# Looking up one more table by one-hot matmuls in a DLRM tower, and giving VectorE back most first compares

## The chip, the cores and the metric

One core of a Trainium2 chip runs the whole program. The metric is the device time of one execution in microseconds (us). TensorE is called PE, its weight loads PEld, VectorE DVE, ScalarE ACT, GpSimd POOL, and the queue that starts most DMAs SP.

## What is computed

```python
e = jnp.stack([tbl_0[ids[:, 0]], ..., tbl_25[ids[:, 25]]], axis=1)
all_emb = jnp.concatenate([bottom_output[:, None, :], e], axis=1)   # (512, 27, 128)
gram = jnp.einsum('bfd,bgd->bfg', all_emb, all_emb)
z = gram[:, _TRIU_I, _TRIU_J]                                       # 351 pairs
h = jnp.concatenate([z, r_bottom_output], axis=1)
h = jnp.maximum(h @ W_top1 + b_top1, 0.0)                           # 479 x 512
h = jnp.maximum(h @ W_top2 + b_top2, 0.0)                           # 512 x 256
y = h @ W_top3                                                      # 256 x 1
```

There are 512 samples and 26 tables of 128 columns. The tables differ in length: one has 125000 rows, others 12500, 1250 or 1000. Everything is float32.

## The kernel before

A sample's row of a table reaches the chip in one of two ways.

**Gathered.** 13 tables (`GATHERED`) are read with indirect DMAs that POOL issues one after the other, one for each table and each tile of 128 samples (`TILES` is 4): 52 in all, L328. The rows lie with samples on the partitions, so PE transposes each block of 128x128 (step "turn", L626) and ACT copies the result into `emb` (L420). Four tables make a group (`GROUPS`), so that 13 tables make three turns of four transposes and one turn of a single one for each tile.

**Looked up.** The 13 tables in `LOOKED_UP` are short. Each is loaded whole into `raw` (SP, a ring of four, L276) with 8 chunks of rows in a table of 1000 rows and 10 in one of 1250 (`LONG`). ACT rounds the table to `hi` (L345), and DVE computes the rest, `lo = raw - hi`, in two halves (L485). ACT also writes `far`, the difference between each id and the partition's first row (L359). A chunk's one-hot matrix is one compare of `far` with the chunk's number, 125x512, on DVE (L498). For the tables for which `by_act` holds, ACT makes the first chunk's matrix in two operations (L384 and L389) and DVE makes one compare fewer. PE then multiplies each chunk of `hi` and of `lo` by its one-hot matrix and sums in PSUM (L588, step "look"). `by_act` holds for the long tables and for those with `paired(j)`, the second of two neighbours whose results ACT copies together into `emb` (L400).

The last two looked-up tables go through step "part" (L614): the same products, in two halves of 256 samples. The first half runs before the interaction starts, and the second is interleaved with the first tile's interaction.

Then come, for each tile of 128 samples, the interaction ("gram", L649, 256 small matmuls, cut by ACT at L429 and DVE at L508), the pairs (L515 to L523 on DVE, "pairs" on PE at L657) and the dense layers ("bottom" L674, "l1" L683, "l2" L693, "l3" L703).

`work_order()` writes out one list of steps by hand, and every engine walks it in that order and does its own share of each step. The dictionary `behind` says which turn stands behind which look. A gram step of tile t waits until the last turn of that tile is copied into `emb` (`emb_turned` against `TURNS`). The two PSUM banks called `ring` are shared by "turn", "pairs", "l2" and "l3" in the order of the list. The one-hot matrices have four buffers (`OH_RING`), `hi` and `lo` two (`HL_RING`).

Of the kernel before, what the change touches and what calls it, by code (L numbers as in the profile page):

```python
# [12 lines left out]
B = 512  # L13
# [3 lines left out]
LANES = 128  # L17
TILES = B // LANES
# [4 lines left out]
U = LANES // Q  # L23


LOOKED_UP = [1, 2, 4, 8, 16, 17, 12, 18, 20, 13, 21, 24, 25]
LONG = [8, 12, 13]
NL = len(LOOKED_UP)
GATHERED = [i for i in range(TABLES) if i not in LOOKED_UP]
NG = len(GATHERED)  # L30
# [33 lines left out]
LOOK = 4  # L64
# [13 lines left out]
FIRST = 4  # L78
# [3 lines left out]
def slot_of(j):  # L82
    return NG + j
# [3 lines left out]
    return KCS[1] if LOOKED_UP[j] in LONG else KCS[0]  # L87


def base_column(j):  # L90

    return 1 if LOOKED_UP[j] in LONG else 0


def work_order():

    order = []

    behind = {2: (0, 0), 3: (0, 1), 4: (0, 2), 5: (0, 3), 6: (1, 0), 7: (1, 1), 8: (1, 2), 9: (1, 3), 10: (2, 0)}
    order += [("compare", 0, 0)]  # L100
    for j in range(NL - 2):
        order += [("compare", j + 1, 0), ("look", j, 0)]
        if j in behind:
            order.append(("turn", *behind[j]))


    order += [("compare", NL - 1, 0), ("part", NL - 2, 0), ("part", NL - 2, 1), ("part", NL - 1, 0), ("part", NL - 1, 1),
              ("turn", 2, 1),
              ("gram", 0, 0), ("part", NL - 2, 2), ("gram", 0, 1), ("part", NL - 2, 3),
              ("gram", 0, 2), ("part", NL - 1, 2), ("turn", 2, 2), ("gram", 0, 3), ("part", NL - 1, 3),  # L110
              ("turn", 2, 3), ("bottom", 0, 0), ("bottom", 0, 1), ("gram", 1, 0), ("turn", 3, 0), ("bottom", 1, 0),
              ("gram", 1, 1), ("pairs", 0, 0), ("gram", 1, 2), ("l1", 0, 0), ("l1", 0, 1), ("gram", 1, 3),
              ("l1", 0, 2), ("l1", 0, 3), ("turn", 3, 1), ("bottom", 1, 1),
              ("gram", 2, 0), ("l2", 0, 0), ("gram", 2, 1), ("l2", 0, 1), ("pairs", 1, 0), ("bottom", 2, 0),
              ("gram", 2, 2), ("l1", 1, 0), ("l1", 1, 1), ("gram", 2, 3), ("l1", 1, 2), ("l1", 1, 3), ("turn", 3, 2), ("bottom", 2, 1),
              ("turn", 3, 3),
# [5 lines left out]
    return order  # L122
# [19 lines left out]
def look_bank(j):  # L142

    return (j - NL + 2) % LOOK
# [11 lines left out]

def paired(j):

    return j > 0 and (NL - 1 - j) % 2 == 0


def by_act(j):

    return LOOKED_UP[j] in LONG or paired(j)


def act_made(j):

    return sum(by_act(i) for i in range(j + 1))


def turn_count(t, g):
# [4 lines left out]
def tower(nc, bottom, ids, ids_t, ids_16, tables, w1, b1, w2, b2, w3, out):  # L177
    ctx = ExitStack()
    with ctx:
# [3 lines left out]
        def sem(name):  # L183
            return ctx.enter_context(nc.semaphore(name))
# [7 lines left out]
        gram = sb("gram", [128, 2, NF, U])  # L192
# [9 lines left out]
        emb = sb("emb", [128, TILES, LANES, FP])  # L202
# [7 lines left out]
        ident = sb("ident", [128, 128])  # L210
# [8 lines left out]
        acc = ctx.enter_context(nc.psum_tensor("acc", [128, GPS + TOP, 512], F32))  # L219
# [12 lines left out]
        row_ready = sem("row_ready")  # L232
        hi_ready = sem("hi_ready")
        lo_ready = sem("lo_ready")
        idb_in = [sem(f"idb_in{k}") for k in range((NL - FIRST + 1) // 2)]
        idt_in = sem("idt_in")
        idt_zero = sem("idt_zero")
        idt_ready = sem("idt_ready")
# [12 lines left out]
        emb_look = sem("emb_look")  # L251
# [19 lines left out]
        @block.sync  # L271
        def _(sp):
            def load_rows(j, c0, c1, landed):
                table = tables[LOOKED_UP[j]].rearrange("(p k) d -> p (k d)", k=chunks(j))
                for p0, p1 in ((0, SPREAD), (SPREAD, KP)):
                    sp.dma_start(raw[p0:p1, j % RAW_RING, c0 * D:c1 * D],  # L276
                                 table[p0:p1, c0 * D:c1 * D]).then_inc(landed, 16)

            def load_ids(k):
                a, b = FIRST + 2 * k, min(FIRST + 2 * k + 2, NL)  # L280
                sp.dma_start(ids_b[:, a - FIRST:b - FIRST, :].rearrange("p j b -> p (j b)"),
                             ids_16[a:b, :].rearrange("j b -> (j b)").unsqueeze(0).broadcast_to([128, (b - a) * B])
                             ).then_inc(idb_in[k], 16)

            sp.dma_start(idt_i[:], ids_t).then_inc(idt_in, 16)
            load_rows(0, 0, chunks(0) // 2, first_raw_in)
            load_rows(0, chunks(0) // 2, chunks(0), raw_in[0])
            load_rows(1, 0, chunks(1), raw_in[1])
            load_rows(2, 0, chunks(2), raw_in[2])
            load_rows(3, 0, chunks(3), raw_in[3])  # L290
            sp.wait_ge(idt_stored, 16)
            load_ids(0)
            for j in range(RAW_RING, NL):

                sp.wait_ge(lo_ready, 2 * (j - RAW_RING + 1))
# [38 lines left out]
        def _(act):  # L334
# [32 lines left out]
            for step, t, part in ORDER:  # L367
                if step == "compare":
# [10 lines left out]
                    if by_act(t):  # L379
# [6 lines left out]
                        n = 2 * t  # L386
# [6 lines left out]
                elif step == "look":  # L393
                    if t + HL_RING < NL:
                        split(t + HL_RING)
                    n = 2 if paired(t) else 1
                    if paired(t) or t == 0:
                        first, b = slot_of(t - n + 1), look_bank(t - n + 1)
                        act.wait_ge(oh_used, 2 * (t + 1))
                        nc.scalar.copy(emb[:, :, :, first:first + n],  # L400
                                       acc[:, b:b + n, :].rearrange("d j (t p) -> d t p j", t=TILES)
                                       ).then_inc(emb_look, n)
                    if t == NL // 2:
                        act.wait_ge(bot_in, 16)
                        nc.scalar.copy(emb[:, :, :, NF - 1].rearrange("d t (u q) -> d t q u", q=Q),
# [1 line left out]
                elif step == "part":  # L407
                    samples, half = divmod(part, 2)
                    if (t, half) == (NL - 1, 1):
                        first, b = slot_of(NL - 2), part_bank(NL - 2, samples)  # L410
# [4 lines left out]
                elif step == "turn":  # L415
                    act.wait_ge(turned, turn_count(t, part))
                    b = bank(step, t, part)
                    slots = GROUPS[part]
                    n = len(slots)
# [12 lines left out]
                elif step == "pairs":  # L432
# [3 lines left out]
                    b = bank(step, t)  # L436
# [15 lines left out]
                elif step == "l2":  # L452
# [4 lines left out]
                    b = bank(step, t, part)  # L457
# [3 lines left out]
                elif step == "l3":  # L461
                    b = bank(step, t)
# [70 lines left out]
        def _(pe):  # L533
# [16 lines left out]

            def warm(count):
                for n in range(count):
                    nc.tensor.matmul(acc[:, look_bank(0), 0:LANES], ident[:], ident[:], start=True, stop=True)

            pe.wait_ge(ident_set, 1)
            warm(WARM_UP)
# [1 line left out]
            for step, t, part in ORDER:  # L558
                b = bank(step, t, part) if step in ("turn", "pairs", "l2", "l3") else None
                if step == "compare":  # L560
# [5 lines left out]
                    for n in range(FIRST):  # L566
                        nc.tensor.matmul(acc[:, spread_bank(n), :], pick[:, n:n + 1].broadcast_to([128, 128]), idt[:],
                                         start=True, stop=True).then_inc(ids_spread, 1)
                    warm(WARM_ON)
                elif step == "look":  # L570
                    if t >= LOOK:

                        pe.wait_ge(emb_look, t - LOOK + (1 if paired(t - LOOK) or t == LOOK else 2))
                    for half in range(2):
                        n = 2 * t + half
                        pe.wait_ge(oh_dve, n + 1)
                        pe.wait_ge(hi_ready, n + 1)
                        for part_of in (hi, lo):
# [3 lines left out]
                            for i in range(each):  # L582

                                k = (i + 1) % each if half == 0 and by_act(t) else i
                                c = each * half + k
                                if part_of is hi and c == 0 and by_act(t):
# [3 lines left out]
                                                      start=(half == 0 and i == 0 and part_of is hi),  # L590
                                                      stop=(half == 1 and i == each - 1 and part_of is lo))
                        mm.then_inc(oh_used, 1)
                elif step == "part":

                    samples, half = divmod(part, 2)
                    b = part_bank(t, samples)
# [3 lines left out]
                    n = 2 * t + half  # L600
# [4 lines left out]
                    for part_of in (hi, lo):  # L605
                        if samples == 0 and part_of is lo:
                            pe.wait_ge(lo_ready, n + 1)
                        for i in range(each):

                            k = (i + 1) % each if half == 0 and by_act(t) else i  # L610
                            c = each * half + k
                            if samples == 0 and part_of is hi and c == 0 and by_act(t):
# [3 lines left out]
                                                  start=(half == 0 and i == 0 and part_of is hi),  # L616
# [12 lines left out]
                elif step == "gram":  # L629
# [7 lines left out]
                    n = UNITS * t + unit  # L637
# [111 lines left out]
```

## Time and profile before

| | |
|---|---|
| median of 3 runs | 112.22 us (112.04 to 113.11) |
| the profiled execution | 113.11 us |
| its span in the trace | 111.3 us |
| PE busy | 102.7 us, 92% |
| DVE busy | 67.5 us, 61% |
| ACT busy | 62.0 us, 56% |
| POOL busy | 55.9 us, 50% |

The profiled execution took 1.8 us more than its span; this is what lies around the span. A busy share is an average over the whole span. Up to 58 us the tables are looked up, and behind that the interaction and the dense layers run, with other engines in demand. The share of each stage has to be read from the slices and from the timelines. Matmuls overlap in the records, so the distance between the starts of two groups tells how long a group really takes.

### The profile page before, as it was taken

What the parts mean: (1) busy time and instruction counts of PE and PEld (TensorE: products, weight loads), DVE (VectorE), ACT (ScalarE), POOL (GpSimd) and SP (SyncE); (2) the same over time, 40 slices, a digit from 0 to 9 for tenths busy, and PEclk for the clock granted to TensorE, in tenths of its full rate; (3) what the DMA queues carried; (4) which work ended last, traced back from release to release, by engine and by line L of the source; (5) the groups of instructions that cost most, each with busy time, mean ns of one, the idle gap of its engine ahead of it and who ended that gap; (6) DMA issues with size and microseconds to landing.
All of it is one profiled execution on the core that took longest, in us unless ns stands there. A gap on an engine that the chain in (4) does not pass through costs nothing.

```text
span 111.3 us, 3670 instructions
## 1 busy us (share of the span) xinstructions
PE 102.7 (92%) x1562; PEld 87.2 (78%) x1562; DVE 67.5 (61%) x151; ACT 62.0 (56%) x105; POOL 55.9 (50%) x59
## 2 busy tenths in 40 slices
PE   4999999999999999899958999976999989999992
PEld 4767778887888887788947889865999978997970
DVE  3599999999999989999980006400910550082010
ACT  5535996992894899986573124242343246234331
POOL 2777787777777777777777777740000000000000
PEclk9999999999999999999999999999999999999999
DMA  2989999999999999999961212220000000000000
GB/s 73 286 243 233 198 236 211 235 228 221 204 223 236 208 229 231 229 198 226 239 175 47 53 53 53 68 56 0 6 6 0 6 6 0 6 9 0 0 0 0
DMA packets 6369, 13.72 MB, mean 123 GB/s; under 512 B 1984, under 2 KB 2640, under 8 KB 6354
## 3 DMA queue, kind: packets, MB, share of 16 engines
q1 hardware_dynamic: 4520, 10.02, 39.6%
q0 software_dynamic: 1664, 3.41, 13.5%
q8 instruction: 12, 0.20, 0.7%
q10 hardware_dynamic: 170, 0.07, 0.3%
q14 instruction: 3, 0.02, 0.1%
HBM read 13.48 MB, written 0.02 MB: 121 GB/s over the span
## 4 chain that ended last, share of the span: by engine, by line
PE 49%; POOL 24%; issue 12%; DMA 9%; ACT 3%; ACTq 0%
POOL rows L328 24%; PE acc L683 11%; PE acc L649 10%; DMA rows<-tbl,ids_sb 7%; PE ring L693 7%; PE acc L614 6%; PE acc L588 6%; PE acc L674 3%; PE ring L626 3%; PE ring L703 2%; DMA ids_sb<-ids 2%; PE ring L657 1%; ACT emb L400 1%; ACT onehot L389 1%; ACT away L384 0%
## 5 line engine op out<-in xcount | busy, mean ns | idle before, releaser
L328 POOL DMA_INDIRECT rows<-tbl,ids_sb x52 | 55.2, 1061 | 17.2 <-issue 15.5
L498 DVE TENSOR_SCALAR onehot<-far 125x512 fp32r<-125x512 f32 x102 | 38.2, 434 | 1.9 <-ACT far L359 1.9
L588 PE MATMUL acc<-onehot,hi 125*128 125x512 f32 x94 | 26.2, 404 | 0.2 <-DVE onehot L498 0.2
L588 PE MATMUL acc<-onehot,lo 125*128 125x512 f32 x94 | 25.0, 390 | 0.0
L508 DVE COPY gram<-acc 128x432 f32<-128x432 f32 x4 | 3.7, 922 | 29.8 <-PE acc L649 29.8
L588 PEld LDWEIGHTS acc<-onehot,lo 125*128 125x128 f32 x94 | 17.7, 188 | 3.8
L588 PEld LDWEIGHTS acc<-onehot,hi 125*128 125x128 f32 x94 | 16.7, 188 | 4.8 <-DVE onehot L498 1.7
L345 ACT CAST hi<-raw 125x1024 fp32r<-125x1024 f32 (+1 forms) x12 | 13.3, 1105 | 11.3 <-DMA raw<-tbl 6.8
L485 DVE TENSOR_TENSOR lo<-raw,hi 125x512 fp32r<-125x512 f32 (+1 forms) x26 | 18.4, 710 | 0.0
L649 PE MATMUL acc<-emb 128*27 128x27 f32 x1024 | 12.9, 192 | 2.7 <-issue 2.7
L649 PEld LDWEIGHTS acc<-emb 128*27 128x27 f32 x1024 | 10.9, 104 | 5.1 <-issue 3.5
L450 ACT ACTIVATE h<-acc,b_sb 128x128 f32<-128x128 f32 x16 | 5.0, 364 | 14.4 <-PE acc L683 14.4
L683 PE MATMUL acc<-zt,w1z 117*128 117x128 f32 x96 | 12.6, 283 | 0.0
L683 PEld LDWEIGHTS acc<-zt,w1z 117*128 117x128 f32 x96 | 11.2, 191 | 0.4 <-ACT zt L437 0.2
L420 ACT COPY emb<-ring 128x512 f32<-128x512 f32 (+1 forms) x16 | 8.6, 544 | 3.5 <-PE ring L626 3.5
L626 PE MATMUL ring<-ident,rows 128*128 128x128 f32 x52 | 8.4, 275 | 0.5 <-DMA rows<-tbl,ids_sb 0.4
L693 PE MATMUL ring<-h,w_sb 128*128 128x128 f32 x64 | 8.7, 282 | 0.1
L693 PEld LDWEIGHTS ring<-h,w_sb 128*128 128x128 f32 x64 | 7.7, 191 | 0.4 <-ACT h L450 0.3
L626 PEld LDWEIGHTS ring<-ident,rows 128*128 128x128 f32 x52 | 6.2, 141 | 2.0 <-issue 1.3
L400 ACT COPY emb<-acc 128x1024 f32<-128x1024 f32 (+1 forms) x6 | 7.2, 1197 | 0.0
L614 PE MATMUL acc<-onehot,hi 125*128 125x256 f32 x32 | 5.9, 301 | 1.2 <-ACT onehot L389 1.2
L359 ACT ACTIVATE far<-ids_b,neg_row 125x512 f32<-125x512 int16 x9 | 6.4, 712 | 0.0
(41 smaller groups left out, 77.9 us busy)
## 6 DMA issues: line engine op xcount, KB each, us to landing
raw<-tbl SPq DMA_DIRECT2D x9, 448.0 KB
raw<-tbl SPq DMA_DIRECT2D x3, 560.0 KB
ids_b<-ids SPq DMA_DIRECT2D x4, 256.0 KB, 10.6
rows<-tbl,ids_sb POOLq DMA_INDIRECT x52, 8.3
w1z<-w SPq DMA_DIRECT2D x1, 702.0 KB
w_sb<-w SPq DMA_DIRECT2D x1, 512.0 KB
raw<-tbl SPq DMA_DIRECT2D x9, 52.0 KB
raw<-tbl SPq DMA_DIRECT2D x2, 224.0 KB
```

The costliest lines, as they stand in the source:

```text
L328: nc.gpsimd.indirect_dma_start(out=rows[:, t, slot, :], out_offset=None, in_=tables[table], in_offset=bass.IndirectOffsetOnAxis(ap=ids_sb[ ...
L345: nc.scalar.copy(hi[:, j % HL_RING, 0:chunks(j) * D], raw[:, j % RAW_RING, 0:chunks(j) * D]).then_inc(hi_ready, 2)
L400: nc.scalar.copy(emb[:, :, :, first:first + n], acc[:, b:b + n, :].rearrange("d j (t p) -> d t p j", t=TILES)).then_inc(emb_look, n)
L420: nc.scalar.copy(emb[:, t, :, slots[0]:slots[0] + n], ring[:, b, 0:n * LANES].rearrange("d (p f) -> d p f", f=n)).then_inc(emb_turned, 1)
L485: nc.vector.tensor_tensor(lo[:, t % HL_RING, start:end], raw[:, t % RAW_RING, start:end], hi[:, t % HL_RING, start:end].bitcast(F32), ALU. ...
L498: ins = nc.vector.tensor_scalar(onehot[:, n % OH_RING, k, :], far[:, t % FAR_RING, :], float(c), None, ALU.is_equal)
L588: mm = nc.tensor.matmul(acc[:, look_bank(t), :], part_of[:, t % HL_RING, c * D:(c + 1) * D], onehot[:, n % OH_RING, k, :], start=(half == ...
L614: mm = nc.tensor.matmul(acc[:, b, 0:PART], part_of[:, t % HL_RING, c * D:(c + 1) * D], onehot[:, n % OH_RING, k, samples * PART:(samples + ...
L626: mm = nc.tensor.transpose(turn[:, :, n], rows[:, t, slot, :], ident[:])
L649: mm = nc.tensor.matmul(acc[QP * q:QP * q + NF, gram_bank(t, unit), k * NF:(k + 1) * NF], one, one, start=True, stop=True)
L683: mm = nc.tensor.matmul(acc[:, top_bank(2 * t + half), m * LANES:(m + 1) * LANES], w1z[:, c, part * 128:(part + 1) * 128], zt[:, t % 2, c, :],
L693: mm = nc.tensor.matmul(ring[:, b, 0:LANES], w2_sb[:, k, part * 128:(part + 1) * 128], h1[:, t % 2, k, :], start=(k == 0), stop=(k == M1 - 1))
```

## The change

Table 15 (1250 rows) moves from the gathered to the looked-up tables, in the last place but one of `LOOKED_UP`, and becomes a long one. So 14 tables are looked up and 12 gathered, with 48 gathers in place of 52 and three full turns for each tile. `by_act` now holds for long tables only, four in place of eight, and `paired(j)` for odd j. The turns are set at other places of the list: (2, 0) and (2, 1) stand together ahead of the first gram, tile 3's turns come earlier, and the turns of a single table are gone.

```diff
-LOOKED_UP = [1, 2, 4, 8, 16, 17, 12, 18, 20, 13, 21, 24, 25]
-LONG = [8, 12, 13]
+LOOKED_UP = [1, 2, 4, 8, 16, 17, 12, 18, 20, 13, 21, 24, 15, 25]
+LONG = [8, 12, 13, 15]
...
+def by_act(j):
+    return LOOKED_UP[j] in LONG
...
-    behind = {2: (0, 0), 3: (0, 1), 4: (0, 2), 5: (0, 3), 6: (1, 0), 7: (1, 1), 8: (1, 2), 9: (1, 3), 10: (2, 0)}
+    behind = {2: (0, 0), 3: (0, 1), 4: (0, 2), 6: (1, 0), 7: (1, 1), 9: (1, 2)}
...
 def paired(j):
 
-    return j > 0 and (NL - 1 - j) % 2 == 0
-
-
-def by_act(j):
-
-    return LOOKED_UP[j] in LONG or paired(j)
...
+    return j % 2 == 1
...
-                    n = 2 if paired(t) else 1
-                    if paired(t) or t == 0:
-                        first, b = slot_of(t - n + 1), look_bank(t - n + 1)
+                    if paired(t):
+                        first, b = slot_of(t - 1), look_bank(t - 1)
                         act.wait_ge(oh_used, 2 * (t + 1))
...
-                        pe.wait_ge(emb_look, t - LOOK + (1 if paired(t - LOOK) or t == LOOK else 2))
+                        pe.wait_ge(emb_look, (t - LOOK) // 2 * 2 + 2)
```

DVE, the third looked-up table (j = 2), which is short, and the first half of the fourth, which is long. A group of compares (`onehot<-far`) stands ahead of each half's subtraction. Before:

```order
L498 TENSOR_SCALAR onehot<-far 125x512 x3
L485 TENSOR_TENSOR lo<-raw,hi 125x512
L498 TENSOR_SCALAR onehot<-far 125x512 x4
L485 TENSOR_TENSOR lo<-raw,hi 125x512
L498 TENSOR_SCALAR onehot<-far 125x512 x4
L485 TENSOR_TENSOR lo<-raw,hi 125x640
```

Changed:

```order
L494 TENSOR_SCALAR onehot<-far 125x512 x4
L481 TENSOR_TENSOR lo<-raw,hi 125x512
L494 TENSOR_SCALAR onehot<-far 125x512 x4
L481 TENSOR_TENSOR lo<-raw,hi 125x512
L494 TENSOR_SCALAR onehot<-far 125x512 x4
L481 TENSOR_TENSOR lo<-raw,hi 125x640
```

The third table has eight compares on DVE where it had seven; the long one keeps its nine, since ACT still makes its first.

PE, from the first part step up to the first gram (`acc<-emb`). Before:

```order
L614 MATMUL acc<-onehot,hi 128x256 x4
L614 MATMUL acc<-onehot,lo 128x256 x4
L614 MATMUL acc<-onehot,hi 128x256 x4
L614 MATMUL acc<-onehot,lo 128x256 x4
L614 MATMUL acc<-onehot,hi 128x256 x4
L614 MATMUL acc<-onehot,lo 128x256 x4
L614 MATMUL acc<-onehot,hi 128x256 x4
L614 MATMUL acc<-onehot,lo 128x256 x4
L626 MATMUL ring<-ident,rows 128x128 x4
L649 MATMUL acc<-emb 27x27 x32
```

Changed:

```order
L610 MATMUL acc<-onehot,hi 128x256 x5
L610 MATMUL acc<-onehot,lo 128x256 x5
L610 MATMUL acc<-onehot,hi 128x256 x5
L610 MATMUL acc<-onehot,lo 128x256 x5
L610 MATMUL acc<-onehot,hi 128x256 x4
L610 MATMUL acc<-onehot,lo 128x256 x4
L610 MATMUL acc<-onehot,hi 128x256 x4
L610 MATMUL acc<-onehot,lo 128x256 x4
L622 MATMUL ring<-ident,rows 128x128 x8
L645 MATMUL acc<-emb 27x27 x32
```

The first of the two parted tables is now a long one, and eight transposes stand between the parts and the first gram where four stood.

PE, between the last two l1 groups of tile 1 (`acc<-zt,w1z`) and tile 3's first gram. Before:

```order
L683 MATMUL acc<-zt,w1z 128x128 x6
L626 MATMUL ring<-ident,rows 128x128 x4
L674 MATMUL acc<-bot,w1b 128x128 x2
L626 MATMUL ring<-ident,rows 128x128
L649 MATMUL acc<-emb 27x27 x32
```

Changed:

```order
L679 MATMUL acc<-zt,w1z 128x128 x6
L670 MATMUL acc<-bot,w1b 128x128 x2
L645 MATMUL acc<-emb 27x27 x32
```

Both turns are gone from here: tile 3 has no fourth turn, and its third stands ahead of tile 2's first gram.

## Rows read from the trace of the kernel before

**Rows 1.** The page: busy share in 40 slices of the span (tenths).

```profile
PE   4999999999999999899958999976999989999992
...
DVE  3599999999999989999980006400910550082010
```

**Rows 2.** The page: lines in the chain that ended last.

```profile
POOL rows L328 24%; PE acc L683 11%; PE acc L649 10%; DMA rows<-tbl,ids_sb 7%; PE ring L693 7%; PE acc L614 6%; PE acc L588 6%; PE acc L674 3%; PE ring L626 3%; PE ring L703 2%; DMA ids_sb<-ids 2%; PE ring L657 1%; ACT emb L400 1%; ACT onehot L389 1%; ACT away L384 0%
```

**Rows 3.** Groups by form: busy us, mean ns, idle before.

```profile
L498 DVE TENSOR_SCALAR onehot<-far 125x512 fp32r<-125x512 f32 x102 | 38.2, 434 | 1.9 <-ACT far L359 1.9
...
L485 DVE TENSOR_TENSOR lo<-raw,hi 125x640 fp32r<-125x640 f32 x6 | 4.9, 814 | 0.0
```

**Rows 4.** Timeline of DVE: start, us, what, idle before.

```profile
4.75 1.52 DVE L498 TENSOR_SCALAR onehot<-far 125x512 fp32r<-125x512 f32 x4 [1.34 <-ACT far L359]
...
8.85 1.48 DVE L498 TENSOR_SCALAR onehot<-far 125x512 fp32r<-125x512 f32 x4
...
12.92 1.14 DVE L498 TENSOR_SCALAR onehot<-far 125x512 fp32r<-125x512 f32 x3
...
16.57 1.54 DVE L498 TENSOR_SCALAR onehot<-far 125x512 fp32r<-125x512 f32 x4
...
21.24 1.09 DVE L498 TENSOR_SCALAR onehot<-far 125x512 fp32r<-125x512 f32 x3
...
41.92 1.51 DVE L498 TENSOR_SCALAR onehot<-far 125x512 fp32r<-125x512 f32 x4 [0.56 <-ACT far L359]
...
57.35 0.67 DVE L485 TENSOR_TENSOR lo<-raw,hi 125x512 fp32r<-125x512 f32 x1
```

**Rows 5.** Timeline of PE, up to the first gram.

```profile
14.40 1.07 PE L588 MATMUL acc<-onehot,hi 125*128 125x512 f32 x4
15.31 1.07 PE L588 MATMUL acc<-onehot,lo 125*128 125x512 f32 x4
...
44.98 0.63 PE L626 MATMUL ring<-ident,rows 128*128 128x128 f32 x4 [0.38 <-DMA rows<-tbl,ids_sb]
...
53.78 0.60 PE L626 MATMUL ring<-ident,rows 128*128 128x128 f32 x4
54.13 0.72 PE L614 MATMUL acc<-onehot,hi 125*128 125x256 f32 x4
54.69 0.64 PE L614 MATMUL acc<-onehot,lo 125*128 125x256 f32 x4
55.17 0.64 PE L614 MATMUL acc<-onehot,hi 125*128 125x256 f32 x4
...
57.88 0.39 PE L614 MATMUL acc<-onehot,hi 125*128 125x256 f32 x1 [1.23 <-ACT onehot L389]
...
59.54 0.60 PE L626 MATMUL ring<-ident,rows 128*128 128x128 f32 x4
60.46 0.89 PE L649 MATMUL acc<-emb 128*27 128x27 f32 x64 [0.32 <-issue]
```

**Rows 6.** Timeline of PE, tile 1's last gram and the start of tile 3's first.

```profile
77.49 0.25 PE L649 MATMUL acc<-emb 128*27 128x27 f32 x6 [1.01 <-issue]
...
89.57 0.27 PE L626 MATMUL ring<-ident,rows 128*128 128x128 f32 x1
90.38 0.73 PE L649 MATMUL acc<-emb 128*27 128x27 f32 x64 [0.54 <-issue]
```

**Rows 7.** Busy us by engine in DVE's lookup stretch; PE clock, DMA share, GB/s.

```profile
4.75:58.02 53.27, 51.32 (x244) 41.16 (x243) 52.72 (x128) 41.56 (x58) 41.69 (x39) 1.00 1.01 224
```

**Rows 8.** The gathers' line: duration ns, first and last start; us to landing.

```profile
L328 POOL DMA_INDIRECT rows<-tbl,ids_sb x52: 940/1088/1360, 3.1 to 72.9; - x52
...
DMA to landing us min/median/max: 2.7/8.3/8.9
```

**Rows 9.** Timeline of ACT: table casts that waited.

```profile
28.24 1.27 ACT L345 CAST hi<-raw 125x1280 fp32r<-125x1280 f32 x1 [2.57 <-DMA raw<-tbl]
...
54.02 1.06 ACT L345 CAST hi<-raw 125x1024 fp32r<-125x1024 f32 x1 [1.92 <-issue]
```

More of the change, by code:

```diff
@@ L87, in chunks, with act_made @@
     return KCS[1] if LOOKED_UP[j] in LONG else KCS[0]
+def by_act(j):
+    return LOOKED_UP[j] in LONG
+def act_made(j):
+    return sum(by_act(i) for i in range(j + 1))
 def base_column(j):
@@ L107, in work_order @@
     order += [("compare", NL - 1, 0), ("part", NL - 2, 0), ("part", NL - 2, 1), ("part", NL - 1, 0), ("part", NL - 1, 1),
-              ("turn", 2, 1),
+              ("turn", 2, 0), ("turn", 2, 1),
               ("gram", 0, 0), ("part", NL - 2, 2), ("gram", 0, 1), ("part", NL - 2, 3),
               ("gram", 0, 2), ("part", NL - 1, 2), ("turn", 2, 2), ("gram", 0, 3), ("part", NL - 1, 3),
-              ("turn", 2, 3), ("bottom", 0, 0), ("bottom", 0, 1), ("gram", 1, 0), ("turn", 3, 0), ("bottom", 1, 0),
+              ("turn", 3, 0), ("bottom", 0, 0), ("bottom", 0, 1), ("gram", 1, 0), ("turn", 3, 1), ("bottom", 1, 0),
               ("gram", 1, 1), ("pairs", 0, 0), ("gram", 1, 2), ("l1", 0, 0), ("l1", 0, 1), ("gram", 1, 3),
-              ("l1", 0, 2), ("l1", 0, 3), ("turn", 3, 1), ("bottom", 1, 1),
+              ("l1", 0, 2), ("l1", 0, 3), ("turn", 3, 2), ("bottom", 1, 1),
               ("gram", 2, 0), ("l2", 0, 0), ("gram", 2, 1), ("l2", 0, 1), ("pairs", 1, 0), ("bottom", 2, 0),
-              ("gram", 2, 2), ("l1", 1, 0), ("l1", 1, 1), ("gram", 2, 3), ("l1", 1, 2), ("l1", 1, 3), ("turn", 3, 2), ("bottom", 2, 1),
-              ("turn", 3, 3),
[1 row of a table added]
               ("gram", 3, 0), ("l2", 1, 0), ("gram", 3, 1), ("pairs", 2, 0), ("l2", 1, 1), ("l3", 0, 0),
@@ L157, in paired @@
 def paired(j):
-    return j > 0 and (NL - 1 - j) % 2 == 0
-def by_act(j):
-    return LOOKED_UP[j] in LONG or paired(j)
-def act_made(j):
-    return sum(by_act(i) for i in range(j + 1))
+    return j % 2 == 1
 def turn_count(t, g):
@@ L234, in tower @@
         lo_ready = sem("lo_ready")
-        idb_in = [sem(f"idb_in{k}") for k in range((NL - FIRST + 1) // 2)]
+        idb_in = [sem(f"idb_in{k}") for k in range((NL - FIRST) // 2)]
         idt_in = sem("idt_in")
@@ L279, in load_ids @@
             def load_ids(k):
[L280 to L283, printed above, removed]
+                sp.dma_start(ids_b[:, 2 * k:2 * k + 2, :].rearrange("p j b -> p (j b)"),
+                             ids_16[FIRST + 2 * k:FIRST + 2 * k + 2, :].rearrange("j b -> (j b)").unsqueeze(0)
+                             .broadcast_to([128, 2 * B])).then_inc(idb_in[k], 16)
             sp.dma_start(idt_i[:], ids_t).then_inc(idt_in, 16)
@@ L395, in _ @@
                         split(t + HL_RING)
-                    n = 2 if paired(t) else 1
-                    if paired(t) or t == 0:
-                        first, b = slot_of(t - n + 1), look_bank(t - n + 1)
+                    if paired(t):
+                        first, b = slot_of(t - 1), look_bank(t - 1)
                         act.wait_ge(oh_used, 2 * (t + 1))
-                        nc.scalar.copy(emb[:, :, :, first:first + n],
-                                       acc[:, b:b + n, :].rearrange("d j (t p) -> d t p j", t=TILES)
-                                       ).then_inc(emb_look, n)
+                        nc.scalar.copy(emb[:, :, :, first:first + 2],
+                                       acc[:, b:b + 2, :].rearrange("d j (t p) -> d t p j", t=TILES)
+                                       ).then_inc(emb_look, 2)
                     if t == NL // 2:
@@ L552, in warm @@
                 for n in range(count):
-                    nc.tensor.matmul(acc[:, look_bank(0), 0:LANES], ident[:], ident[:], start=True, stop=True)
+                    nc.tensor.matmul(acc[:, 0, 0:LANES], ident[:], ident[:], start=True, stop=True)
             pe.wait_ge(ident_set, 1)
```

1 row of the table behind is left out of this document.

## The prediction

> **What bounds the kernel now.** I read the page first, then the chain that ended last, then the timelines of DVE and PE. In the page's slices DVE and PE are both nearly full up to about 58 us and only PE after that [rows 1]. DVE's 61% is an average over two stages: nearly all busy in the first, mostly idle in the second. From 4.75 to 58.02 us DVE is busy 52.7 of 53.3 us and PE 51.3 [rows 7]. The chain that ended last goes through POOL's gathers for a quarter of the span [rows 2]. That is misleading: it jumps to POOL at one wait of 0.38 us for gathered rows [rows 5] and then follows POOL back to the start. So three engines might set the pace of the first stage, and the timelines must say which.
>
> On DVE the only pause in the lookups is 0.56 us ahead of table j = 9 [rows 4]. PE needs 0.91 us for four 512-column matmuls (start 14.40 to start 15.31, [rows 5]), so 3.65 us for a short table of 16 and 4.55 us for a long one of 20, and 0.35 us for a turn of four transposes (53.78 to 54.13), 0.09 us each. DVE takes 4.06 us for a short table with all eight compares (start 8.85 to start 12.92), 3.65 us where ACT makes one (12.92 to 16.57), and 4.67 us for a long one (16.57 to 21.24) [rows 4]. The two engines are thus within a few per cent of each other before the change: a short table with a turn is 4.0 us on PE. Near the end PE is the later one: it begins j = 11 at 54.13 us [rows 5], while DVE, whose last instruction ends at 58.02 [rows 4], had by then all of that table's compares behind it (4.06 us ahead of the last table's 3.8).
>
> **The change: DVE.** It gets 14 compares more, 116 for 102: nine for table 15 (ten chunks, ACT makes one), and five for the tables j = 2, 4, 8, 10 and the last, which ACT no longer helps. It also gets two subtractions of 640 columns. I take the sum by tables. The count before is five short tables in full, five helped, three long. After it is ten short in full and four long: 10 x 4.06 + 4 x 4.67 = 59.3 us, where the stream before was 53.27 less the pause of 0.56, 52.7 us. That is +6.6 us. The other way gives the same: 14 compares at about 0.36 us of spacing and two subtractions at about 0.74 us are 6.5 us. The means in [rows 3] (busy 38.2 us over 102 compares is 0.375 us; 0.81 us for the subtraction) would give 6.9, an upper bound, since neighbours overlap a little.
>
> The pause of 0.56 us waits for ACT's `far`. ACT comes to that late since it makes the first chunk for j = 8 just ahead of it, behind a run of copies. That chunk is gone, and a table lasts longer on DVE. I count the pause as gone, with 0 to 0.6 us as bounds. DVE then ends at 4.75 + 59.3 = 64.0 us, which is **+6.0 us**.
>
> A rule of the Trainium skill (VectorE: DVE Perf Modes, the section on the TRN2 errata) puts a one-source operation from and to SBUF at 58 cycles plus the elements over the perf mode's factor, at 0.96 GHz. With factor 2 for fp32 that is (58 + 256) / 0.96 = 327 ns for a compare, so 14 of them would cost 4.6 us and not 5.0. The trace shows a spacing of about 0.36 us, so it disagrees by a tenth, and the sum goes by the trace.
>
> **The change: PE up to the first gram.** PE's own work to the end of the first parts is 14.40 + 7 short looks (25.6) + 3 long (13.7) + 6 turns (2.1) + 36 half-width matmuls at 0.12 us (54.69 to 55.17 for four, [rows 5]; 4.3) = 60.1 us, where I start from 14.40 because up to there PE waits for DVE. DVE ends at 64.0. So PE is now the one that waits, for each half's compares and `lo`, and turns fall into its gaps: a short table is 4.00 us with its turn against DVE's 4.06. A long one with a turn is 0.2 us over, which the next tables take up. PE's last half part then comes right behind DVE's last subtraction: four `lo` matmuls of 0.12 us. I allow 0.06 us for the signal between the engines. The turns begin at 64.0 + 0.06 + 0.48 = 64.55 us, where they began at 59.54 [rows 5].
>
> Before, PE waited 1.23 us for ACT's first chunk of the very last table [rows 5]. ACT came late to it because the cast of that table had waited for PE [rows 9]. ACT no longer makes it. This is why +6.0 on DVE becomes **+5.0 us** on PE. If that wait is replaced by one for the last cast, the +6 comes back. I think not: the cast starts when look j = 11 ends (DVE begins j = 12 at 64.0 - 4.06 - 4.67 = 55.3 us, and PE has four `lo` matmuls left, so about 56.3) or when the table lands, and DVE needs it only behind the last table's first four compares, at 59.9 + 1.5 = 61.4.
>
> Behind the parts, eight transposes stand where four stood. They cost nothing: the first gram waits for ACT's copy of the parted tables, 0.92 us after the last part matmul [rows 5], and eight transposes are 0.7 us. The first gram starts at 65.5 us for 60.46, **+5.0 us**.
>
> **The change: behind the first gram.** PE sets the pace here: DVE's and ACT's slices are mostly empty [rows 1]. 18 transposes stood behind the first gram, 16 do now: -0.18 us. The parts' second half has 20 + 16 matmuls for 32: +4 x 0.12 = +0.48 us. The wait of 0.54 us ahead of tile 3's first gram was for ACT's copy of a turn issued just ahead of it [rows 6]; its tile's last turn now stands in front of tile 2's first gram, so -0.54 us. Next in line there is the next l2 step, which waits for ACT's relu behind l1; the turns and the wait no longer cover it, one bottom step and one gram still do. No row prices it, so I leave 0 to 0.3 us for it, half of the wait that goes, and take 0. Sum: **-0.2 us**.
>
> **Edits at nothing.** POOL's gathers stay 1.39 us apart (52 from 3.1 to 72.9 us) [rows 8]; 48 end by 3.1 + 48 x 1.37 = 69 us. Tile 3's last group is then needed ahead of tile 2's first gram, near 84 us, and the rows land at most 8.9 us behind their issue. The gathers for which PE waited 0.38 us at 44.98 are used later now and have one fewer ahead of them. ACT was busy for 41.6 of 53.3 us [rows 7]; it loses four first chunks, one pair copy and three turn copies, and gains one cast and one `far`. The weights are queued behind one table more (priced below), and no l1 step needs them until some 13 us behind the first gram.
>
> **Sum.** +5.0 - 0.2 = +4.8 us on a span of 111.3, so 116.1, and 117.9 us for the profiled execution of 113.11. That execution is the slowest of the three; against the median of 112.22 the same step gives **117.0 us**.
>
> **Rivals.**
> *PE stays the bound (0.08).* The point is where 14 compares more cost DVE no more than 2 us: if a compare took 0.33 us and not 0.36 beside the lighter ACT, 116 of them give back 3.5 us, DVE ends near 60.5 us, and PE's own work decides. Then the parts end at 60.1 for 59.54 (+0.6 us, the wait for ACT being gone), and the tail gives back 0.2: 112.6 us, no slower than before. With two pauses like the one of 1.01 us in tile 1's last gram [rows 6] gone as well it would be 110.6. For it speaks that PE was as full as DVE [rows 7] and behind it. Against it: DVE's groups take the same time at 8.85 us, when PE was waiting, as later [rows 4], so their time is their own. I give 0.06 to the same and 0.02 to faster.
>
> *DMA becomes the bound (0.04).* The 16 DMA engines are full throughout at 224 GB/s [rows 7], and casts did wait for tables, 2.57 us at the longest [rows 9]. The change adds 0.77 MB of table and ids: 3.4 us at that rate. The 14th table must land by 60 us. Up to and with it are queued ten tables of 0.51 MB, four of 0.64, ten rows of ids spread to 0.13 MB each and 0.26 MB of bottom output, 9.25 MB, beside gathers of 66 KB each 1.37 us, 48 GB/s. At 224 GB/s all this is through by 54 us. At 198 it would be 62, the cast 1.3 us later, and DVE 1.9 us late: 119 us. That is the price if contention takes an eighth of the rate.
>
> *PE's clock falls (0.04).* PE now pauses ahead of each half table, about 0.1 to 0.4 us. It had more of such pauses from 6 to 14 us, and the granted clock of the whole stretch is 1.00, 2.4 GHz [rows 7]. At 1.2 GHz a short look would take 7.3 us against DVE's 4.06, +3.2 us for each table so hit: 120 us with one, over 123 with two. The Trainium skill (TensorE: Matmul & The Clock Gate, Part 1) has the gate lower PE's clock after idling; by that rule, too, it is the pauses' length that would have to grow.
>
> *The forecast (0.84).* It holds if the first stage ends with DVE.
>
> **Range and chances.** The forecast's own bounds are 115.7 to 118.4: 0.6 for `far`, 0.4 for the larger means, 0.3 for the l2 step, 0.5 for the spread of runs, and on the low side 0.4 for cheaper compares and 0.6 for pauses in the grams. I widen it a little to **115.4 to 118.7** for a pause that moves to another place in the instruction stream. Runs of this kernel cannot be told apart by less than about 1%. Faster by over 1%: 0.02. Within 1%: 0.06. Slower by over 1%: 0.92.
>
> **What would show it.** In the changed profile DVE should have no gap over 0.3 us from 4.75 us until it ends at 64.0, with 116 compares at a mean busy of about 0.375. PE should show short waits for DVE's `onehot` or `lo` all through the looks, none for ACT's `onehot` at the end, and start its first gram at 65.5. From there to the end should be 50.6 us for 50.8. The prediction is wrong if DVE has waits for `far` or for `hi` (then ACT or DMA decides), if DVE ends earlier than 63 us, or if the distance from the first gram to the end changes by more than 1 us.

## The result, and the profile after

The changed kernel takes 116.72 us (median of 4 runs, 116.58 to 116.83) where the kernel before, on the same chip, takes 112.66. The ratio of the means, over more executions, is 1.038, with a 95% interval of 1.034 to 1.042. It is slower, as forecast, by 4.1 us in the medians and 4.3 us by the ratio; the prediction was 4.8 us more, at 117.0 us. Executions more than 1.5% above the fastest of their kernel are left out of all ratios here. The profiled execution took 117.0 us with a span of 115.1 us.

First the slices of the page of the changed kernel, which answer to [rows 1], and the lines in the chain that ended last, which answer to [rows 2].

```profile
PE   4999999999999998999995999997899999999993
...
DVE  3599999999999999999999100640280083055001
```

```profile
DVE onehot L494 23%; PE acc L679 11%; DMA raw<-tbl 9%; PE acc L645 9%; DVE lo L481 8%; PE ring L689 7%; PE acc L610 6%; PE acc L670 3%; PE ring L622 2%; PE ring L699 2%; PE acc L584 1%; PE acc L549 1%; ACT emb L396 1%; ACT emb L401 1%; ACT gram L425 1%
```

DVE is full for longer, and the chain now names DVE's compares (L494) and subtractions (L481) where it named POOL's gathers before. It also follows one table's load for 10.9 us (`DMA raw<-tbl`, 9%), though DVE never waits there, as its timeline shows. The groups by form (busy us, mean ns) answer to [rows 3]:

```profile
L494 DVE TENSOR_SCALAR onehot<-far 125x512 fp32r<-125x512 f32 x116 | 43.4, 433 | 1.3 <-ACT far L356 1.3
...
L481 DVE TENSOR_TENSOR lo<-raw,hi 125x640 fp32r<-125x640 f32 x8 | 6.5, 808 | 0.0
```

A compare still costs 0.374 us of busy time (43.4 / 116). The pause of 0.56 us for `far` is gone: all that is left of waits there is the start. The timeline of DVE shows the same (start, us, what), beside [rows 4]:

```profile
4.71 1.53 DVE L494 TENSOR_SCALAR onehot<-far 125x512 fp32r<-125x512 f32 x4 [1.33 <-ACT far L356]
...
12.89 1.47 DVE L494 TENSOR_SCALAR onehot<-far 125x512 fp32r<-125x512 f32 x4
...
16.95 1.47 DVE L494 TENSOR_SCALAR onehot<-far 125x512 fp32r<-125x512 f32 x4
...
42.41 1.47 DVE L494 TENSOR_SCALAR onehot<-far 125x512 fp32r<-125x512 f32 x4
...
63.19 0.68 DVE L481 TENSOR_TENSOR lo<-raw,hi 125x512 fp32r<-125x512 f32 x1
```

The table at 12.89 us, which took 3.65 us with ACT's help, takes 4.06. DVE ends at 63.87 us; it ended at 58.02. The row of the windows for this stretch says that it never stopped, and that the clock (1.00) and the transfers (221 GB/s) are those of [rows 7]:

```profile
4.75:63.60 58.85, 56.52 (x264) 45.17 (x263) 58.85 (x144) 38.39 (x49) 46.18 (x42) 1.00 1.01 221
```

The timeline of PE around the parts answers to [rows 5]:

```profile
36.22 0.60 PE L622 MATMUL ring<-ident,rows 128*128 128x128 f32 x4
...
40.31 0.60 PE L622 MATMUL ring<-ident,rows 128*128 128x128 f32 x4
...
46.17 0.50 PE L584 MATMUL acc<-onehot,hi 125*128 125x512 f32 x1 [0.69 <-ACT onehot L386]
...
57.65 0.76 PE L610 MATMUL acc<-onehot,hi 125*128 125x256 f32 x5
...
61.30 0.71 PE L610 MATMUL acc<-onehot,hi 125*128 125x256 f32 x4 [0.58 <-issue]
...
63.32 0.75 PE L610 MATMUL acc<-onehot,hi 125*128 125x256 f32 x4 [0.72 <-DVE onehot L494]
63.92 0.74 PE L610 MATMUL acc<-onehot,lo 125*128 125x256 f32 x4
64.50 1.04 PE L622 MATMUL ring<-ident,rows 128*128 128x128 f32 x8
65.47 0.74 PE L645 MATMUL acc<-emb 128*27 128x27 f32 x64
```

PE is held twice in the last table (0.58 us ahead of its first half, 0.72 ahead of its second), its last four `lo` matmuls follow DVE's last subtraction, and the first gram starts at 65.47 us for 60.46. That is +5.0 us. Behind it PE's timeline answers to [rows 6]:

```profile
78.28 0.31 PE L645 MATMUL acc<-emb 128*27 128x27 f32 x15 [0.79 <-issue]
...
82.22 0.42 PE L645 MATMUL acc<-emb 128*27 128x27 f32 x31 [0.29 <-issue]
...
93.87 0.61 PE L670 MATMUL acc<-bot,w1b 128*128 128x128 f32 x4
94.41 0.74 PE L645 MATMUL acc<-emb 128*27 128x27 f32 x64
```

Tile 3's first gram (94.41) follows its neighbour without a wait. The two pauses in tile 1's grams are 0.79 and 0.29 us; before, the later of the two alone was 1.01 us and the first 0.80. From the first gram to the end it is 49.6 us for 50.8, so the whole is +5.0 - 1.2 = +3.8 us of span. This compares one execution of each kernel, and the one of the kernel before was among its slower ones (113.11 us for a median of 112.66).

### The profile page after: what moved, and what is told of

It reads as the page before. It is cut to its first block, busy times and chain, and to the rows that moved or that the text cites. A ratio compares the mean times of both kernels' runs of the same rounds, so it can differ in the third digit from the quotient of the medians.

```text
span 115.1 us, 3710 instructions
## 1 busy us (share of the span) xinstructions
PE 107.8 (94%) x1582; PEld 91.1 (79%) x1582; DVE 73.9 (64%) x167; ACT 58.8 (51%) x95; POOL 53.0 (46%) x55
## 4 chain that ended last, share of the span: by engine, by line
PE 44%; DVE 31%; DMA 9%; issue 7%; ACT 6%; POOL 0%; SPq 0%; ACTq 0%; DVEq 0%; POOLq 0%
DVE onehot L494 23%; PE acc L679 11%; DMA raw<-tbl 9%; PE acc L645 9%; DVE lo L481 8%; PE ring L689 7%; PE acc L610 6%; PE acc L670 3%; PE ring L622 2%; PE ring L699 2%; PE acc L584 1%; PE acc L549 1%; ACT emb L396 1%; ACT emb L401 1%; ACT gram L425 1%
## 5 line engine op out<-in xcount | busy, mean ns | idle before, releaser
L325 POOL DMA_INDIRECT rows<-tbl,ids_sb x48 | 52.3, 1090 | 15.9 <-issue 14.3
L494 DVE TENSOR_SCALAR onehot<-far 125x512 fp32r<-125x512 f32 x116 | 43.4, 433 | 1.3 <-ACT far L356 1.3
L584 PE MATMUL acc<-onehot,hi 125*128 125x512 f32 x102 | 28.8, 405 | 0.9 <-ACT onehot L386 0.7
L584 PE MATMUL acc<-onehot,lo 125*128 125x512 f32 x102 | 27.1, 390 | 0.0
L584 PEld LDWEIGHTS acc<-onehot,hi 125*128 125x128 f32 x102 | 18.4, 190 | 6.5 <-DVE onehot L494 2.1
L584 PEld LDWEIGHTS acc<-onehot,lo 125*128 125x128 f32 x102 | 19.1, 188 | 4.1
L481 DVE TENSOR_TENSOR lo<-raw,hi 125x512 fp32r<-125x512 f32 (+1 forms) x28 | 20.0, 715 | 0.0
L416 ACT COPY emb<-ring 128x512 f32<-128x512 f32 x12 | 7.0, 591 | 4.2 <-PE ring L622 4.2
L396 ACT COPY emb<-acc 128x1024 f32<-128x1024 f32 x6 | 7.2, 1192 | 0.0
L622 PE MATMUL ring<-ident,rows 128*128 128x128 f32 x48 | 7.1, 274 | 0.0
L610 PEld LDWEIGHTS acc<-onehot,hi 125*128 125x128 f32 x36 | 4.8, 188 | 2.2 <-DVE onehot L494 1.3
```

The lines of the kernel that those rows point to most:

```text
L325: nc.gpsimd.indirect_dma_start(out=rows[:, t, slot, :], out_offset=None, in_=tables[table], in_offset=bass.IndirectOffsetOnAxis(ap=ids_sb[ ...
L396: nc.scalar.copy(emb[:, :, :, first:first + 2], acc[:, b:b + 2, :].rearrange("d j (t p) -> d t p j", t=TILES)).then_inc(emb_look, 2)
L481: nc.vector.tensor_tensor(lo[:, t % HL_RING, start:end], raw[:, t % RAW_RING, start:end], hi[:, t % HL_RING, start:end].bitcast(F32), ALU. ...
L494: ins = nc.vector.tensor_scalar(onehot[:, n % OH_RING, k, :], far[:, t % FAR_RING, :], float(c), None, ALU.is_equal)
L584: mm = nc.tensor.matmul(acc[:, look_bank(t), :], part_of[:, t % HL_RING, c * D:(c + 1) * D], onehot[:, n % OH_RING, k, :], start=(half == ...
L610: mm = nc.tensor.matmul(acc[:, b, 0:PART], part_of[:, t % HL_RING, c * D:(c + 1) * D], onehot[:, n % OH_RING, k, samples * PART:(samples + ...
```

## The experiments

All kernels are compared with the kernel before in runs on the same chip. "13" names an edit of the kernel before, "14" one of the changed kernel.

### 24 compares fewer (14)

```diff
                         for k in range(1 if by_act(t) and half == 0 else 0, chunks(t) // 2):
+                            if t >= 2 and k == 1:
+                                continue
```

> The changed kernel (14 looked-up tables), with the second one-hot compare of each half left out for the third table on: 24 compares fewer on VectorE, nothing else less (PE multiplies the stale matrices). My theory: VectorE's compares and subtractions are the floor of the changed kernel's first stage, and they now end at 63.9 - 24 x 0.36 = 55.2 us, so TensorE's own work decides; the first gram starts near 61.0 us in place of 65.5 and the time is about 112.5 us against the changed kernel's 116.7. Rival, transfers of tables set the pace: the first gram stays within 1 us of 65.5. Rival, TensorE was already the bound in the changed kernel: no change either.

Measured: 114.42 us, ratio 1.020 (1.014 to 1.025), 2.3 us less than the changed kernel; about 4.2 had been expected. The last waits and steps on DVE and the first gram on PE, from their timelines:

```profile
54.55 0.83 DVE L481 TENSOR_TENSOR lo<-raw,hi 125x640 fp32r<-125x640 f32 x1 [0.86 <-ACT hi L342]
...
60.15 0.67 DVE L481 TENSOR_TENSOR lo<-raw,hi 125x512 fp32r<-125x512 f32 x1
```

```profile
61.46 1.04 PE L624 MATMUL ring<-ident,rows 128*128 128x128 f32 x8
62.43 0.74 PE L647 MATMUL acc<-emb 128*27 128x27 f32 x64
```

And from the list of who waited for whom (us in total, times, longest):

```profile
DVE lo L481 <- ACT hi L342: 3.8, 4, 1.2
```

The first gram came 3.0 us earlier, so both rivals, that transfers or PE set the pace of the changed kernel, are out. It did not come 4.4 earlier. Once DVE is lighter it waits for ACT's cast, and the cast for a buffer that PE frees, so DVE ended at 60.82 us and not at 55.2, and the first gram still follows it by 1.6 us. The parts end at 61.46 us, where my sum of PE's own work had 60.1. The floor below DVE's is thus 1.4 us higher than I had put it, and only 3.0 us below DVE's. By PE's timeline about 0.8 us of the 1.4 are PE's own waits in this loop of three engines. The rest is the price of the six turns, each 0.1 us above what I had taken: the four matmuls right behind a turn take 1.02 us (40.18 to 41.20), others 0.91.

### ScalarE helps the long tables alone (13), twice

```diff
-    return LOOKED_UP[j] in LONG or paired(j)
+    return LOOKED_UP[j] in LONG
```

> The kernel before, 13 looked-up tables, with only the rule of who makes a first chunk changed: ScalarE helps the three long tables alone, so VectorE gets 5 compares more. My theory: VectorE ends at 58.0 + 5 x 0.37 - 0.56 (its pause for ScalarE goes) = 59.3 us, and TensorE's last part follows 0.54 us behind: first gram about 60.8 for 60.46, time +0.3 to +0.4 us, hardly measurable. Rival, the relief of ScalarE is worth more than VectorE's load since TensorE waited 1.2 us for it: 0.6 us or more faster. Rival, each compare costs its full time: +1.9 us.

Measured: 114.26 us in the median of four, but 112.30 in one of them. The windows of the profiled execution (us, PE busy, clock, DMA share, GB/s) show why:

```profile
58.00:60.00 2.00, 1.27 (x7) 0.74 0.27 66
60.00:62.00 2.00, 2.00 (x54) 0.50 0.14 33
62.00:64.00 2.00, 2.00 (x93) 0.91 0.32 74
```

The granted clock fell to 0.50, 1.2 GHz, for some 3 us. It is the level of the prediction's third rival, here in another kernel. I therefore ran the kernel again, beside one that has work in PE's waits.

> The 13-table kernel in which ScalarE helps the long tables alone, once more and beside the next one. In its first run the profile showed two waits of 0.7 us of TensorE ahead of the last table's two halves, and behind them a granted clock of 0.50 from 59 to 62 us. My theory: the granted clock falls again in most executions behind these two waits, and those executions take about 114.3 us, the others 112.3. Rival, the fall came from that chip or that hour: 112.3 us throughout.

Measured: 112.87 us, ratio 1.004 (1.001 to 1.007). Five compares more on DVE cost 0.5 us with 13 tables; 0.3 to 0.4 had been expected. The full 1.9 us and the gain that the two rivals gave are out. Two of ten executions had a mean clock of 0.985 over the span, and they took 113.74 and 114.14 us; in the first run it was three of four. The profiled one was among them:

```profile
56.63 0.71 PE L614 MATMUL acc<-onehot,hi 125*128 125x256 f32 x4 [0.70 <-issue]
...
58.65 0.79 PE L614 MATMUL acc<-onehot,hi 125*128 125x256 f32 x4 [0.72 <-DVE onehot L498]
59.25 1.22 PE L614 MATMUL acc<-onehot,lo 125*128 125x256 f32 x4
```

Two waits of 0.7 us stand ahead of the point from which the matmuls take twice as long.

### Work in those waits (13)

```diff
                     if samples == 0:
+                        if t == NL - 1:
+                            for _ in range(2):
+                                nc.tensor.matmul(acc[:, GPS + TOP - 1, 0:LANES], ident[:], ident[:], start=True, stop=True)
                         pe.wait_ge(oh_dve, n + 1)
```

> The same kernel with two 128x128 matmuls (results unused, in a bank not in use) ahead of each half of the last table, so that TensorE works in the two waits of 0.7 us. Nothing else changes. My theory: the waits are what lowers the clock, so that with 0.5 us of work in each the granted clock stays at 1.00 and the time is 112.4 us in all executions. Rival, the fall has another cause: it is as frequent as in the kernel without them, at 114.3 us.

Measured: no execution of ten had its clock lowered (0.999 or 1.000 in all), but the time is 113.26 us, ratio 1.008 (1.004 to 1.012), and not 112.4. The kernel without the added work had falls in 2 of 10 executions on the same chip and in 3 of 4 on the first one. None of 10 fits the theory and is too few to settle it. In the profile the first gram starts at 61.31 us, about where it does with the clock lowered; DVE ended 0.6 us later than in the run beside it (59.75 for 59.20 us). A wait of 0.39 us for ACT's `far` at 42.76 us, long before the added work, is most of that, and may be chance. Filling the waits is no gain.

### ScalarE helps eight tables again (14), and none (14)

```diff
 def by_act(j):
-    return LOOKED_UP[j] in LONG
+    return LOOKED_UP[j] in LONG or j in (2, 4, 8, 10)
```

> The changed kernel, in which ScalarE also makes the first chunk of the short tables j = 2, 4, 8 and 10 again (eight helped tables in all, but not the last). VectorE has 4 compares fewer. My theory: it ends 4 x 0.38 = 1.5 us earlier, at 62.4 us, and the time falls by 1.5 us to about 115.2 us. Rival, ScalarE comes late with them or with far, so that VectorE or TensorE waits: a gain under 0.7 us. Rival, TensorE's own work decides: no gain.

Measured: 115.43 us, ratio 1.030 (1.026 to 1.034); 115.2 had been expected. The other direction:

```diff
 def by_act(j):
-    return LOOKED_UP[j] in LONG
+    return False
```

> The changed kernel (14 looked-up tables) with every first chunk on VectorE, none on ScalarE: 120 compares for 116. My theory: VectorE is the floor, so four compares cost 4 x 0.36 = 1.4 us, and the time is 118.2 us. With the run where eight were helped this makes a line of about 0.37 us for a compare: 112, 116 and 120 compares. Rival, TensorE or the transfers decide: no change, 116.7.

Measured: 118.14 us, ratio 1.053 (1.048 to 1.058); 118.2 had been expected. DVE's last instruction with 112 compares, and with 120:

```profile
61.59 0.68 DVE L481 TENSOR_TENSOR lo<-raw,hi 125x512 fp32r<-125x512 f32 x1
```

```profile
64.49 0.68 DVE L481 TENSOR_TENSOR lo<-raw,hi 125x512 fp32r<-125x512 f32 x1
```

PE's first gram follows 1.6 us behind DVE's end in both, as in the changed kernel (rows of PE, with 112 compares and with 120):

```profile
63.87 0.74 PE L645 MATMUL acc<-emb 128*27 128x27 f32 x64
```

```profile
66.78 0.74 PE L645 MATMUL acc<-emb 128*27 128x27 f32 x64
```

So with 14 looked-up tables the time follows DVE's end: 62.27, 63.87 and 65.17 us for 112, 116 and 120 compares, against 115.43, 116.72 and 118.14 us. Eight compares are 2.9 us, 0.36 each. The estimate from the rule of the Trainium skill (VectorE: DVE Perf Modes, the section on the TRN2 errata) is 0.327 us; these runs, too, come out a tenth above it.

These kernels also split the change. Taking four short tables from ACT costs 1.3 us by the medians (116.72 less 115.43) and 1.0 by the ratios. The rest, about 3 us, belongs to table 15 itself, together with the last table's first chunk and the changed turns, which no run here takes apart.

### 48 gathers (13)

```diff
                     for slot in slots:
+                        if slot == NG - 1:
+                            continue
...
-                        mm = nc.tensor.transpose(turn[:, :, n], rows[:, t, slot, :],
+                        mm = nc.tensor.transpose(turn[:, :, n], rows[:, t, min(slot, NG - 2), :],
```

> The kernel before with the four gathers of the thirteenth gathered table left out (its place is filled by transposing the twelfth again): POOL issues 48 in place of 52 and all else stays. My theory: POOL's chain is not what bounds, although the chain that ended last runs through it for a quarter of the span; the time falls by 0 to 0.4 us (PE's one wait for gathered rows of 0.38 us). Rival, the gathers' chain decides the first stage: each of the first three left out gives 1.39 us, so some 2 to 4 us faster.

Measured: 111.93 us, ratio 0.998 (0.994 to 1.002): no change that can be told. The lines in its chain that ended last:

```profile
PE acc L590 38%; PE acc L686 11%; PE acc L652 11%; PE ring L696 7%; PE acc L616 6%; PE ring L629 5%; PE acc L677 3%; PE ring L706 2%; PE acc L555 2%; DVE onehot L500 1%; PE ring L660 1%; ACT emb L402 1%; ACT far L361 1%; PE acc L569 1%; ACT onehot L391 1%
```

POOL's 24% of the span [rows 2] has left the chain altogether and the time is the same. The chain had gone over to POOL at a wait of 0.38 us, and what stood behind was slack.

### Tile 3's turns earlier (13), and the last chunk on VectorE too (13)

```diff
-              ("gram", 2, 2), ("l1", 1, 0), ("l1", 1, 1), ("gram", 2, 3), ("l1", 1, 2), ("l1", 1, 3), ("turn", 3, 2), ("bottom", 2, 1),
-              ("turn", 3, 3),
+              ("gram", 2, 2), ("l1", 1, 0), ("l1", 1, 1), ("turn", 3, 2), ("turn", 3, 3), ("gram", 2, 3), ("l1", 1, 2), ("l1", 1, 3), ("bottom", 2, 1),
```

> The kernel before with tile 3's last two turns, (3, 2) and (3, 3), moved ahead of tile 2's last gram step; nothing else changed. My theory: the wait of 0.54 us ahead of tile 3's first gram was for the copy of the turn issued just ahead of it; it goes, and the time falls by 0.5 us, to 0.995 of before. Rival, the l2 step behind it loses its cover and waits for the relu: a gain of 0.2 us or none. Rival, the moved turns wait for their gathered rows: slower by up to 1 us.

Measured: 112.01 us, ratio 0.996 (0.992 to 1.000), for 0.995 expected: a gain at the edge of what can be told. PE's timeline has the five transposes in the new place and no wait where [rows 6] had one:

```profile
85.41 0.71 PE L625 MATMUL ring<-ident,rows 128*128 128x128 f32 x5
...
88.16 0.61 PE L673 MATMUL acc<-bot,w1b 128*128 128x128 f32 x4
88.70 0.74 PE L648 MATMUL acc<-emb 128*27 128x27 f32 x64
```

With this edit and one more:

```diff
-    return LOOKED_UP[j] in LONG or paired(j)
+    return LOOKED_UP[j] in LONG or (paired(j) and j < NL - 1)
```

> The kernel before with the same two turns moved and, besides, the last table's first chunk made on VectorE in place of ScalarE (one compare more on VectorE, 103 for 102). My theory: TensorE's wait of 1.2 us for ScalarE goes, VectorE ends 0.4 us later and sets the first gram at 58.4 + 0.6 + 0.9 = 59.9 for 60.46; with the 0.5 us of the turns the time falls by 1.0 us, to 0.991 of before. Rival, one wait takes the other's place (VectorE's last table comes late to TensorE): only the 0.5 us of the turns. Rival, TensorE's waits in front of the parts bring its clock down as in the run where ScalarE helped the long tables alone: 1.5 to 2 us slower than that.

Measured: 111.86 us, ratio 0.992 (0.987 to 0.996), for 0.991 expected. It is the fastest kernel here, by 0.8% against the kernel before. Its profiled execution was one in which PE waited 0.82 and 1.08 us for gathered rows, so its span is not compared; the slack of the gathers is thus small enough to run out in some executions. In one of the ten executions (113.22 us) the mean clock was 0.985, as the third theory had allowed.

### The instruction stream shifted (13)

```diff
                     warm(WARM_ON)
+                    for n in range(32):
+                        nc.tensor.matmul(acc[0:NF, look_bank(0), 0:NF], ident[:, 0:NF], ident[:, 0:NF], start=True, stop=True)
```

> The kernel before with 32 narrow matmuls (27 columns, 64 instructions of TensorE's matmul stream, their results unused) put behind the warm-up, where TensorE waits for VectorE anyway. In the kernel before and in the changed one TensorE pauses, for nothing that the profile shows, behind the same two counts of matmuls, 715 and 842 by the records, though that is another place of the program in each. My theory: the pauses come with the place in the instruction stream, so they stay behind 715 and 842 records and thereby move 64 matmuls ahead in the program; their sum may change by several tenths of a us, and the time by as much, within 1 us of before. Rival, they belong to the program's steps (a bank or a copy not ready): they stay at the same step, behind about 779 and 906 records.

Measured: 114.83 us, ratio 1.020 (1.014 to 1.027), more than the 1 us allowed for. Half of it is that the first gram starts 1.1 us late, at 61.57: the 64 added matmul records took 2.0 us ahead of the first look. The pauses in its grams are 2.55 us for 1.81, on PE's timeline:

```profile
65.61 0.25 PE L651 MATMUL acc<-emb 128*27 128x27 f32 x7 [1.37 <-issue]
...
94.65 0.41 PE L651 MATMUL acc<-emb 128*27 128x27 f32 x30 [1.18 <-issue]
```

They stand behind 461 and 1350 matmul records counted from the start. Neither the 715 and 842 of my theory nor the 779 and 906 of the rival is right as it was put. But 461, 715, 842 and 1350 lie on one grid: 461 + 2 x 127 = 715, 715 + 127 = 842, 842 + 4 x 127 = 1350. Pauses of all the kernels read here fall on it within two records, with 48 gathers at 462, 716 and 844, in the 14-table kernels at 715, 842 and 1478, though these are other steps in each. A pause that belongs to a step would have moved by 64 records here.

The DMA record says more. On each page a queue of its own carries instructions, 12 transfers of 16 KB in the kernel before:

```profile
q8 instruction: 12, 0.20, 0.7%
```

The twelve traces have 25 such pauses, of 0.2 to 1.4 us, and every one of them ended 1.2 to 1.6 us after one of these transfers had landed. In the kernel before the transfers landed at 72.10 and 76.09 us and PE went on at 73.65 and 77.49. Here they landed at 64.14 and 93.27 and PE went on at 65.61 and 94.65. So it looks as if PE had used up its instructions, and the pause lasts until the next block can be used. This is read from the times; no run changes the transfers, and why one lands when it does stays open.

## Why the prediction was right

**DVE is the floor, +6.0 us.** Right: it ended at 63.87 us for 64.0, by 59.2 us of unbroken work for 59.3. The three kernels with 112, 116 and 120 compares show that the end of the program follows it.

**+5.0 us at the first gram.** Right: 65.47 us for 65.5. PE came 0.63 us behind DVE for 0.54 (the turns begin at 64.50), and the wait for ACT's last chunk is gone, with eight transposes in the shadow of ACT's copy. What that wait alone is worth is not settled: the kernel with both edits is 0.4% faster than that with the turns alone, with intervals that overlap.

**PE waits all through the looks.** Wrong. I expected short waits for DVE in every look. From 18.4 to 57.65 us PE had one wait, of 0.69 us, and that was for ACT's first chunk of j = 9, behind the copy of the bottom rows. The step that failed is the 4.00 us for a short table with its turn: it takes 4.09 us (36.22 to 40.31), more than DVE's 4.06. So PE could not catch up with DVE where a turn stood. It began a table 0.5 to 0.9 us after that table's first compares were done from the first long table on, 1.5 us after them behind its one wait, and caught up in the parts. It cost nothing, since the end is set by DVE's last subtraction. PE's own floor was mis-sized with it: the parts ended at 61.46 us when DVE was lightened, where I had 60.1. So the rival in which PE stays the bound would have come out near 114 us (that kernel took 114.42), not at 112.6.

**The tail, -0.2 us.** This is the term that was mis-sized: it measured -1.2, a change of more than 1 us, which the prediction had named as a sign of being wrong. The wait of 0.54 us went as said, and the edit of the kernel before alone gives 0.4% for it. The l2 step kept its cover: it begins at 95.08 us, right behind its gram. The larger parts and the fewer transposes come to about +0.1 for +0.3. What I had left out of the sum and put in the range only are the pauses in tile 1's grams, 1.81 us before and 1.08 after: -0.7 us. Not all of this is the change. Five traces of 13-table kernels whose PE stream is the same up to there have 0.56 to 1.82 us of these pauses, with 1.82 and 1.25 in two executions of one kernel, and the four 14-table ones 0.79 to 1.33. The means are 1.3 and 1.1 us.

**The number.** That 117.0 us came within 0.3 of the 116.72 measured is in part luck. The forecast step was +4.8 us, and +4.1 to +4.3 was measured; it was added to 112.22 us, and the kernel before took 112.66 beside the changed one.

**Edits at nothing.** Right. POOL's chain was slack: 48 gathers in the kernel before change nothing that can be told. (They start 1.37 us apart by [rows 8], not 1.39; nothing hangs on it.)

**The clock.** In the changed kernel it stayed at 1.00, as given with 0.96. Yet the mechanism is near: an edit of the kernel before, with two waits of 0.7 us at the same place, had it lowered in 5 of 14 executions at about 1 to 2 us each. The changed kernel has the same two waits (0.58 and 0.72 us) and no lowered clock in any of its 21 executions, nor have the kernels with 112 and 120 compares in 4 each, with two such waits of 0.54 to 0.66 us. So the waits alone do not decide it, and what does stays open. The Trainium skill (TensorE: Matmul & The Clock Gate, Part 1) has the gate lower the clock after idling; the rows agree that it fell behind waits, and that it did so in only some executions of one program.

## What to carry to other kernels

Where two engines are within some per cent of each other, work out the total of each up to the point where the stage ends, and let the larger decide; a fast path for one engine that is paid by the other (fewer gathers for more compares) is then priced by the second alone. Before you believe a chain that ended last, look at the wait through which it leaves an engine: a wait of 0.38 us carried a quarter of the span here and was worth nothing. And a step placed right ahead of its reader had it wait 0.54 us for the copy; set a few steps earlier, nobody waited for it.

## What the runs showed that was not expected

PE's pauses of 0.2 to 1.4 us lie at multiples of 127 or 128 matmul records from each other, in kernels of different programs, and end 1.2 to 1.6 us after a 16 KB transfer of instructions has landed. Inserting or taking away instructions of PE moves them to other steps, and their sum also differs by 0.6 us between two executions of one kernel: as much as a deliberate edit of this kernel is worth. Two profiles, one of each kernel, can't price a change to better than that.

PE's granted clock fell to 0.50 for about 3 us behind two waits of 0.7 us that stood 1.3 us apart, in 5 of 14 executions, and with matmuls in those waits in none of 10. One of ten executions of the kernel with both edits had a lowered clock too.
